# Leaving the retention blocks on VectorE, and routing sequence by sequence, in a transformer kernel with routed experts

**Profile.** How to read it: one execution, slowest core, us unless ns; L and a number is a source line. 1 busy time by engine, 2 the same in 40 slices (tenths; PEclk the granted TensorE clock), 3 DMA queues, 4 the chain that set the end, 5 groups by cost and what they waited for, 6 DMA issues and landing times.

```text
span 903.0 us, 19351 instructions
## 1 busy us (share of the span) xinstructions
PE 651.6 (72%) x6492; PEld 449.4 (50%) x6492; DVE 618.9 (69%) x1907; ACT 344.5 (38%) x597; POOL 291.5 (32%) x514
## 2 busy tenths in 40 slices
PE   2587888787886230899955678898798982399990
PEld 0244545444555220899943134444344442399990
DVE  6988926887934583588856577678478745387874
ACT  1323144334343420444414045555464571244440
POOL 1223421223452177255530200210511312355551
PEclk9799979999997655799985589999999995599995
DMA  9301199511120011455533612221312000255554
GB/s 214 110 11 57 54 167 183 119 54 48 48 65 1 12 45 50 128 162 165 169 115 110 137 30 55 74 57 43 93 47 60 21 10 16 79 163 153 166 151 145
DMA packets 102626, 81.01 MB, mean 90 GB/s; under 512 B 8380, under 2 KB 92796, under 8 KB 102364
## 3 DMA queue, kind: packets, MB, share of 16 engines
q1 hardware_dynamic: 97744, 70.19, 31.6%
q0 software_dynamic: 4544, 9.38, 3.0%
q10 hardware_dynamic: 240, 0.20, 0.1%
HBM read 54.56 MB, written 23.20 MB: 86 GB/s over the span
## 4 chain that ended last, share of the span: by engine, by line
PE 46%; DVE 22%; issue 9%; POOL 8%; ACT 6%; DMA 6%; SPq 2%; ACTq 0%; DVEq 0%; POOLq 0%
PE PC L2009 7%; PE PA L1999 5%; PE PB L1999 5%; POOL rows_dram L751 5%; DVE rmax L1328 4%; PE P L2093 3%; DVE pm L959 3%; PE PA L2053 3%; PE PA L2051 3%; PE PC L1960 2%; DMA ffn_w<-in_w 2%; PE PA L1945 2%; PE PA L1868 2%; ACT kst L1471 1%; PE PB L1945 1%
## 5 line engine op out<-in xcount | busy, mean ns | idle before, releaser
L1328 DVE TENSOR_REDUCE rmax<-PA 128x1 f32<-128x512 f32 (+3 forms) x256 | 120.1, 489 | 54.4 <-PE PA L2053 47.3
L763 POOL DMA_INDIRECT outs_dram<-va,ids x78 | 82.3, 1055 | 94.0 <-DVE va L1262 88.8
L751 POOL DMA_INDIRECT rows_dram<-va,idx x64 | 63.5, 992 | 106.5 <-DVE va L1191 88.6
L2009 PE MATMUL PC<-ffn_w,pm 128*128 128x128 f32 x624 | 87.0, 282 | 2.4 <-DMA ffn_w<-in_w 2.2
L2053 PE MATMUL PA<-kst,qst 96*128 96x512 bf16 (+3 forms) x256 | 83.6, 332 | 0.0
L2051 PE MATMUL PA<-mqb,idb 128*128 128x128 bf16 x256 | 60.2, 236 | 24.5 <-DVE rmax L1328 16.7
L2009 PEld LDWEIGHTS PC<-ffn_w,pm 128*128 128x128 f32 x624 | 75.8, 192 | 3.7 <-DMA ffn_w<-in_w 3.1
L1618 ACT ACTIVATE kv_b<-P 128x256 f16<-128x256 f16 x78 | 29.9, 384 | 120.2 <-PE P L1988 120.2
L1779 PE MATMUL P<-const,xn 128*128 128x128 f32 x92 | 17.8, 327 | 75.2 <-ACT xn L1561 25.5
L1252 DVE SCALAR_TENSOR_TENSOR pm<-PB,invb,decay 128x512 f32<-128x512 f32 x78 | 58.5, 750 | 19.6 <-ACT decay L1626 13.3
L2051 PEld LDWEIGHTS PA<-mqb,idb 128*128 128x128 bf16 x256 | 25.3, 99 | 87.0 <-DVE rmax L1328 48.3
(11 more groups left out here) (249 smaller groups left out, 1481.1 us busy)
## 6 DMA issues: line engine op xcount, KB each, us to landing
ffn_w<-in_w SPq DMA_DIRECT2D x78, 256.0 KB
rows_dram<-wall SPq DMA_DIRECT2D x1, 8385.0 KB, 50.9
X<-in_w SPq DMA_DIRECT2D x32, 256.0 KB, 2.9
proj_w<-rows_dram SPq DMA_DIRECT2D x78, 65.0 KB, 2.0
qst<-parts_dram SPq DMA_DIRECT2D x48, 96.0 KB
kst<-parts_dram SPq DMA_DIRECT2D x48, 96.0 KB
parts_dram<-qkp SPq DMA_DIRECT2D x16, 256.0 KB, 2.6
X<-in_x SPq DMA_DIRECT2D x8, 256.0 KB, 4.8
```

Source lines behind the costliest of these rows:

```text
L751: nc.gpsimd.indirect_dma_start(out=rows_dram, out_offset=bass.IndirectOffsetOnAxis(ap=idx[:, t, r:r + 1], axis=0), in_=xrow[:, t, :], in_o ...
L763: nc.gpsimd.indirect_dma_start(out=outs_dram, out_offset=bass.IndirectOffsetOnAxis(ap=ids[:, k % YB:k % YB + 1], axis=0), in_=ysb[:, k % Y ...
L1328: nc.vector.tensor_reduce(rmax[:, i, h % HG:h % HG + 1], PA[:, n % 2, 0:(i + 1) * P], AX_X, ALU.max).then_inc(pair_sb[n % 2], 1)
L2009: ins = mm(PC[:, k % 2, 0:D], eT[:, k % 2, f, :], w2b[k % WB2][:, f, :], start=f == 0, stop=f == FB - 1)
```

**Old kernel.**

| what | us |
|---|---|
| median of 3 runs | 905.34 |
| profiled execution, its own time | 904.89 |
| its span | 903.0 |
| VectorE, one `leave_factors` of two sequences, with the sum ahead of it (292.25 to 297.71) | 5.5 |
| VectorE, `route` of a sequence (328.17 to 331.6) | 3.5 |
| VectorE, `choose_slots` of a sequence after it (331.54 to 334.3) | 2.7 |
| VectorE, one fused operation on a 128x128 tile, alone | 0.35 |
| GpSimd, one `norm_factors` (250.98 to 255.5) | 4.6 |

**Computes.**

```python
x = x + blocks(LN(x))        # 2 layers of retention and feed-forward, then layer_norm(x, lnf_g, lnf_b)
x = x + ffn(LN(x))           # 8 experts of width 512, the best 2 of each token
x = x + attention(LN(x))     # causal, 16 heads of 8
x = x + ffn(LN(x))           # the same experts again
# in the blocks, per layer:
h = layer_norm(x, ln2_g[i], ln2_b[i])
h = gelu(h @ ffn1_w[i] + ffn1_b[i]) @ ffn2_w[i] + ffn2_b[i]
x = x + h
# ffn:
probs = softmax(x @ gate_w)
expert_weights, expert_indices = top_k(probs, 2)
expert_weights = expert_weights / expert_weights.sum(-1)
for i in range(8):
    wi = where(expert_indices == i, expert_weights, 0).sum(-1)
    out += ((silu(x @ w1[i]) * (x @ w3[i])) @ w2[i]) * wi
```

**Patch.** The sequence's last norm is applied by VectorE in two fused operations a tile: (R - mean) * gain, then that times the inverse deviation plus X. The next norm takes its statistics from VectorE, its factors from GpSimd (sequences 0 to 2) or VectorE (3), and is applied by ScalarE. TensorE does all down projections without holding a part back, with one router (sequence 0) before the last; counts follow their own router. VectorE has a fixed order of the work of the four sequences (`leave_and_route`). In the attention, GpSimd does `part_rests(3)` before the scatters of sequence 0 of the second expert layer rather than after them. In the cut diff, `inverse_deviations` is the part of `norm` that computes 1/sqrt(var + eps), unchanged.

```diff
-BY_ACT = [2 + 2 * layer for layer in range(LAYERS)] + [LNC, LNM2]
+BY_ACT = [2 + 2 * layer for layer in range(LAYERS)] + [LNM1, LNC, LNM2]
+B_M1, B_C, B_M2 = (BY_ACT.index(n) * SEQ for n in (LNM1, LNC, LNM2))
...
-            def leave_blocks(s):
-
-                pool.wait_ge(lnf_sb, s + 1)
-                pool.wait_ge(shift_sb, SEQ)
-                r = slice(TPS * s, TPS * s + TPS)
-                link(nc.gpsimd.tensor_tensor(xn[:, r, :], xn[:, r, :],
-                                             lnf[:, 0, :].unsqueeze(1).to_broadcast([P, TPS, D]), ALU.mult))
-                nc.gpsimd.tensor_tensor(X[:, r, :], X[:, r, :], xn[:, r, :], ALU.add).then_inc(left_sb, 1)
...
                 add_shift(s)
-            for s in range(SEQ):
-                leave_blocks(s)
+            for s in range(SEQ - 1):
+                norm_factors(B_M1 + s)
             for m in range(2):
                 for s in range(SEQ) if m == 0 else (SEQ - 1,):
                     scatter_rows(m, s)
...
                     part_rests(1)
                     for s in range(SEQ):
                         add_bo(s)
-                    for s in range(SEQ - 1):
-                        if s + 2 < SEQ:
-                            part_rests(s + 2)
-                        norm_factors(A + SEQ + s)
+                    part_rests(2)
+                    norm_factors(B_M2)
+                    part_rests(3)
+                    scatter_rows(1, 0)
+                    for s in range(1, SEQ - 1):
+                        norm_factors(B_M2 + s)
...
-                    if layer + 1 < LAYERS:
-                        norm(3 + 2 * layer, s, R, xn)
-                        if s < 2:
-                            largest_weight(E - 2 + s)
-                    else:
-                        leave_factors(s)
-                        if s == 1:
-                            route(0, 0)
...
+            def leave(s):
+
+                add_ffn(LAYERS - 1, s)
...
+                y = inverse_deviations(TPS)
+                for k in range(TPS):
+                    t = TPS * s + k
+                    ins = nc.vector.scalar_tensor_tensor(out=xn[:, t, :], in0=R[:, t, :], scalar=mv[:, k, 0:1],
+                                                         in1=lnf[:, 0, :], op0=ALU.subtract, op1=ALU.mult)
+                link(ins)
+                dve.wait_ge(shift_sb, s + 1)
+                for k in range(TPS):
+                    t = TPS * s + k
+                    ins = nc.vector.scalar_tensor_tensor(out=X[:, t, :], in0=xn[:, t, :], scalar=y[:, k:k + 1],
+                                                         in1=X[:, t, :], op0=ALU.mult, op1=ALU.add)
+                link(ins)
+                row_sums(s)
+                mean_variance(B_M1 + s)
+
+            def leave_and_route():
+
+                leave(0)
+                leave(1)
+                route(0, 0)
+                leave(2)
+                choose_slots(0, 0)
+                route(0, 1)
+                choose_slots(0, 1)
+                leave(3)
+                mean_factors(B_M1 + 3)
+                for s in (2, 3):
+                    route(0, s)
+                    choose_slots(0, s)
+
...
                 if m == 0:
-                    choose_slots(m, 0)
-                    route(m, 1)
-                    leave_factors(SEQ)
-                    for s in range(2, SEQ):
-                        choose_slots(m, s - 1)
-                        route(m, s)
+                    leave_and_route()
                 else:
                     route(m, SEQ - 1)
-                choose_slots(m, SEQ - 1)
+                    choose_slots(m, SEQ - 1)
...
                             normalize(2 + 2 * layer, SEQ - 1)
                     if s == SEQ - 2 and layer + 1 < LAYERS:
                         turn_queries_keys((layer + 1) * SEQ)
-                    if s >= 2 and layer + 1 == LAYERS:
-                        leave_normalize(s - 2)
-                if layer + 1 == LAYERS:
-                    logits(0, 0)
-
...
                                          scale=invb[:, k % 2:k % 2 + 1]).then_inc(m1_si, 1)
 
                 if m == 0:
-                    leave_normalize(2)
-                    exp_logits(m, 0)
-                    high_rows(m, 0)
-                    logits(m, 1)
-                    keep_counts(m, 0).then_inc(ring_sb, 1)
-                    leave_normalize(3)
-                    exp_logits(m, 1)
-                    high_rows(m, 1)
-                    logits(m, 2)
-                    leave_normalize(SEQ)
-                    keep_counts(m, 1).then_inc(ring_sb, 1)
-                    exp_logits(m, 2)
-                    high_rows(m, 2)
-                    logits(m, 3)
-                    keep_counts(m, 2).then_inc(ring_sb, 1)
-                    exp_logits(m, 3)
-                    high_rows(m, 3)
+                    normalize(LNM1, 0)
+                    for s in range(SEQ):
+                        logits(m, s)
+                        if s == 0:
+                            normalize(LNM1, 1)
+                        exp_logits(m, s)
+                        high_rows(m, s)
+                        if s in (1, 2):
+                            normalize(LNM1, s + 1)
+                        keep_counts(m, s).then_inc(ring_sb, 1)
                 else:
                     normalize(LNM2, SEQ - 1)
                     logits(m, SEQ - 1)
                     exp_logits(m, SEQ - 1)
                     high_rows(m, SEQ - 1)
-                keep_counts(m, SEQ - 1).then_inc(ring_sb, 1)
+                    keep_counts(m, SEQ - 1).then_inc(ring_sb, 1)
                 tile_turned(m * NTL)
                 for k in range(m * NTL, (m + 1) * NTL):
                     if k + 1 < (m + 1) * NTL:
...
                     if b >= 2:
                         pe.wait_ge(f2_up, b - 1)
                     for k in range(TPS):
-                        if k == TPS - 1 and layer + 1 == LAYERS and s >= 2:
-                            route(0, s - 2)
-                            if s == SEQ - 1:
-                                count(0, 0).then_inc(ring_ps, 1)
                         bank = PC[:, b % 2, k * D:(k + 1) * D]
                         for f in range(FB):
                             ins = mm(bank, hT[:, b % 2, f, k * P:(k + 1) * P], ffn2_w[:, layer, f, :], start=f == 0,
                         up(s + 1)
                     if s == SEQ - 2 and layer + 1 < LAYERS:
                         front((layer + 1) * SEQ)
+                    if s == SEQ - 1 and layer + 1 == LAYERS:
+                        route(0, 0)
                     down(s)
 
                 pe.wait_ge(f1_sb, SEQ * FB * (layer + 1))
...
                                  stop=f == FB - 1)
                     ins.then_inc(m2_ps, 1)
 
+                for s in range(SEQ) if m == 0 else (SEQ - 1,):
+                    if (m, s) != (0, 0):
+                        route(m, s)
+                    count(m, s).then_inc(ring_ps, 1)
                 if m == 0:
                     pe.wait_ge(f2_up, LAYERS * SEQ)
-                if m == 0:
-                    for s in range(2, SEQ):
-                        route(m, s)
-                        count(m, s - 1).then_inc(ring_ps, 1)
-                else:
-                    route(m, SEQ - 1)
-                count(m, SEQ - 1).then_inc(ring_ps, 1)
                 wait_ring(pe, "count", m, SEQ - 1)
                 first, end = m * NTL, (m + 1) * NTL
                 turn_tile(first)
```

More of the change, by code:

```diff
@@ L139, in routes @@
         for s in range(SEQ):
-            out += [("turn", (LNM1, LNM2)[m], s), ("router", m, s)] + ([("count", m, s - 1)] if s else [])
-        return out + [("count", m, SEQ - 1)]
+            out += [("turn", (LNM1, LNM2)[m], s), ("router", m, s), ("count", m, s)]
+        return out
     def att(s):
@@ L308, in mixer_kernel @@
         idh = state[:, 1, 0:P // 2].bitcast(F16)
-        facs = state[:, 1, P // 2:P // 2 + 8 * TPS].rearrange("p (b f j k) -> p b f j k", b=2, f=2, j=2)
         late = decay[:, :, :].rearrange("p h n -> p (h n)")
@@ L447, in mixer_kernel @@
         f2_up = sem("f2_up")
-        lnf_sb = sem("lnf_sb")
-        fac_sb = sem("fac_sb")
         shift_sb = sem("shift_sb")
-        left_sb = sem("left_sb")
         lg_d = sem("lg_d")
@@ L836, in norm, with inverse_deviations @@
                 link(ins)
+                y = inverse_deviations(tiles)
+                for k in range(tiles):
+                    t = TPS * s + k
+                    ins = nc.vector.tensor_scalar(out[:, t, :], src[:, t, :], mv[:, k, 0:1], y[:, k:k + 1],
+                                                  ALU.subtract, ALU.mult)
+                if n in TURNED:
+                    ins.then_inc(xn_ready, count)
+                else:
+                    link(ins)
+            def inverse_deviations(tiles):
                 v, y, z = (rs[:, i, 0:tiles] for i in range(3))
@@ L847, in norm @@
```

(72 more changed lines are left out.)

**Estimate beforehand.** The prediction took GpSimd's 32 scatters before the first experts as the bound, with VectorE setting the pace after the change. Sum: 905.3 - 16.6 (this stage) - 4 (attention) = 884.7 us; predicted 884.5, between 878 and 892.

**After the run.** The kernel now needs 2.5% less time.

The kernel after took 881.58 us, the median of 4 runs (878.6 to 884.78), beside 905.08 us for the kernel before (4 runs, 903.0 to 907.67). The ratio is 0.9745, with a 95% interval of 0.9715 to 0.9776: 23.5 us faster. The forecast was 884.5 us, between 878 and 892. The profiled execution of the kernel after took 881.72 us, with a span of 879.9.

What follows compares the result with a forecast made beforehand.

Steps and rivals of the forecast that it cites:

- Scatters bound the stage: Before the first experts: GpSimd's 32 back-to-back scatters take 40.3 us; first start and feeding of later ones set the time.
- That the gain comes by taking the down projections off the path: Before the scatters: third and fourth down projections, unbroken, end near 280 and 286 us; the fourth ended at 307.6.
- VectorE sets the pace: Before the experts: VectorE leaves a sequence in about 8.2 us; scatters start at 299, 19 us earlier, gaining 16.6 us.
- Four microseconds in the attention: In the attention: ScalarE waits 5.3 us for GpSimd's rest behind eight scatters; putting these after it gains 4 us.
- The way to a slower kernel: VectorE, held by a late factor or router, has sequence 3's slots after 350 us; some 910 us, chance 0.01.

**Why the prediction was right, and where a step missed.**

The forecast was 884.5 us and the kernel took 881.6, from 905.1 us before. The main cause is the earlier start of GpSimd's 32 scatters. They run back to back, mostly 1.26 us apart; from the first to the last it is 40.6 us before the change and 40.3 after, and the experts follow 7 us after the last is issued in both. Counted from the stage's first up projection, the last feed-forward of the blocks, the first scatter starts after 49.2 us instead of 67.8, and the first expert matmul comes 19.1 us sooner.

**Scatters bound the stage: right.** With a single wait added, so that the first scatter comes only after all four sequences have left, the kernel took 891.6 us, 10.0 more. So more than half of the stage's gain is scattering while VectorE still works on the last sequence. The rest, 7.6 us, is that four sequences have left sooner (60.2 us into the stage instead of 67.8). What of it the two fused operations a tile, or VectorE's fixed order, give by themselves was not tried.

**That the gain comes by taking the down projections off the path: wrong as a cause of the whole.** The prediction opened its account of the change with it: the fourth down projection ended only at 307.6 us, held behind the router of sequence 1, and would end near 286. With the projections of sequences 2 and 3 interrupted as before, and everything else as after, the kernel took 880.0 us, no more than the 881.6 with them whole. VectorE takes the sums of these two sequences at 287 and 304 us, after either way of projecting. In the kernel before, unbroken projections alone gave 6.5 us (897.9), with the first scatter 61.7 us into the stage, and VectorE then waited 3.85 us for GpSimd to leave the sequence before. So the hold cost time only while what it held for came late: the interrupted fourth projection went on at 305.5 us with the old way of leaving and at 291.3 with the new. Whole projections and the new way of leaving take away mostly the same wait, and their gains do not add.

**VectorE sets the pace: right, its pieces a little too long.** The prediction had GpSimd through with its norm factors of the third sequence, and ready to scatter, 49 us into the stage, and the first scatter came at 49.2. It forecast that GpSimd would wait 2 to 3 us for the slots of sequence 2, since VectorE would have them 71.8 us into the stage. There was no wait: they were ready at 68.8, and GpSimd came to them at 70.0. A sequence's leaving took 7.9 us where the forecast's schedule had 8, the factors of the last sequence 2.5 where it had 3, and route and slots together 6.1 where it had 7, although the rows of the kernel before give 3.5 and 2.7 for them. So the whole lead of the first scatter was kept, and the stage gave 19.1 us where the sum had 16.6. That is the term of the sum that was mis-sized.

**Four microseconds in the attention: about right, from a balance not seen.** With GpSimd's rest of sequence 3 computed after the eight scatters again, the kernel took 885.0 us, 3.4 more, with overlapping intervals; the stretch that holds it is 63.5 us on average in three traces with the old order and 60.1 in three with the new. The 5.3 us wait of ScalarE did go. But the earlier GpSimd subtraction now lands on a VectorE cast of 16 columns, which takes 1.99 us instead of 0.17, and TensorE and ScalarE wait for the maxima behind it. The prediction took 4 of the 5.3 us without naming this cost, so its size is in part luck. Keeping these two apart, here and at the same place one sequence earlier, brought the kernel to 874.4 us.

**The way to a slower kernel did not come.** A slower kernel, of some 910 us, needed VectorE to have the slots of sequence 3 later than 350 us; it finished them at 328.9, while GpSimd reached that sequence at about 332.6.

The measured gain of 23.5 us is accounted for by 19.1 us in the stage, from one pair of traces, and 3.4 in the attention, from the medians; the remaining 1 us is within the 6 us by which runs of the kernel after differ, and no run here explains it.

**What to carry to other kernels.**

Where one engine issues a fixed train of transfers that gates the next stage, compute when it can start and whether each later piece is ready before the train reaches it. Here the stage got 19.1 us shorter although VectorE's busy time grew from 618.9 to 628.8 us, since the added work went where VectorE had been idle. And an interruption that costs much in one arrangement may cost nothing in the next, so test each part of such a change by itself. And a difference of 2 us between two traces may be the clock of one of them: look at a second trace of the same work.

**What was not expected of the hardware.**

A VectorE cast of 128x16, 0.17 us alone, took 1.99 us when it was issued 0.2 us after a GpSimd subtraction of 2.14 us on SBUF, and ended with it. VectorE's maxima over PSUM ran beside the same GpSimd operation unslowed, as the timelines of VectorE and GpSimd show in the kernel where the two were kept apart (four of 128x512, 0.69 us each):

```profile
617.60 2.75 DVE L1329 TENSOR_REDUCE rmax<-PA 128x1 f32<-128x512 f32 x4
```

```profile
617.71 2.12 POOL L665 TENSOR_TENSOR qkp<-R,qkp 128x1024 bf16<-128x1024 f32 x1 [2.62 <-DVE decay L1343]
```

The Trainium skill, page "SBUF — State Buffer", section "Who interferes with whom", states that VectorE's second port pair is shared with GpSimd and held exclusively for a whole instruction, that a copy or cast can take it when its operands meet the conditions for that, and that a `tensor_reduce` never contends on trn2. The traces agree with it on the cast (1.99 us) and on the maxima (0.69 us each).

A stop of TensorE of 2.3 us behind such a cast was followed by some 3 us at the 1.2 GHz level in the kernel after, at both casts, and 1.8 us of blocking then cost 3.2 and 3.3 us of the attention. In two other traces the same stop behind the second cast left the granted clock at 1.00, and the cast cost 1.8 us. A short wait on GpSimd, which is not the bottleneck there (it started its subtraction about 1 us later), bought back 5.7 to 7.2 us.
